# Copying turned tokens on two engines, new order strings, and earlier routing in a 32-image tower kernel

## What was changed

Of the eight pieces of the turned tokens, ScalarE copies four and VectorE the other four. `ORDER_0` and `ORDER_1` are new permutations of the same letters. The subtraction of the weights' means becomes a part of its own behind `token` of image 0. The routing is cut into `rate` (softmax, bias, group choice) and `rank` (expert ranks, one-hots, weights, counts): for images 0 to 29 they are interleaved with `att1` of the last two images, and for the last two images (6 of 96 columns) with `last` of image 31. The loads of the expert weights wait for the last uses of the tiles that they overwrite, not for the last image, and the expert table's matmuls move into `close`. Tiles of the routing move to other hosts accordingly.

```diff
+ORDER_RATE = "bbbbr" * 8 + "b" * 8
+ORDER_RANK = "bbbk" * 11 + "b" * 7
+ORDER_END = "l" * 6 + "c" * 19 + "l" * 4 + "c" + "l" * 4
...
     alone("token", 0)
+    alone("weights", 0)
     alone("first", 0)
...
-    alone("att1", NB - 2)
+    weave(ORDER_RATE, part("att1", NB - 2), part("rate", 0))
     weave(ORDER_0, part("middle", NB - 1), part("last", NB - 2))
-    alone("att1", NB - 1)
-    alone("last", NB - 1)
+    weave(ORDER_RANK, part("att1", NB - 1), part("rank", 0))
+    weave(ORDER_END, part("last", NB - 1), part("close", 1))
...
+        ROUTED = (slice(0, 3 * (NB - 2)), slice(3 * (NB - 2), NCOL))
...
+        def token_rows(cg, odd):
+
+            dst = h0[64 * (cg % 2):64 * (cg % 2) + 64, cg // 2, 1:T].rearrange("p (n r e) -> p e r n", r=4, e=2)
+            src = PS[64 * odd:64 * odd + 64, 5, :].rearrange("p (r q n) -> p r q n", r=4, q=4)
+            return dst[:, odd], src[:, :, cg, :]
...
-            sp.wait_ge(images_done, 1)
+            sp.wait_ge(qk0_proj.sem, qk0_proj.at(NB - 1, 8))
             sp.dma_start(ew1[:, :, :], a["ew1"]).then_inc(experts_loaded, 16)
+            sp.wait_ge(wo0_done.sem, wo0_done.at(NB - 1, 1))
             sp.dma_start(ew3, a["ew3"].rearrange("p c n -> p c n")).then_inc(experts_loaded, 16)
             sp.dma_start(ew2, a["ew2"]).then_inc(experts_loaded, 16)
...
+            def close(i):
+                pe.wait_ge(n3.done.sem, n3.done.at(NB - 1, 1))
+                pe.wait_ge(experts_loaded, 48)
+                for s, w in enumerate((ew1, ew3)):
+                    for b in range(2):
+                        for c in range(C):
+                            m = mm(PS[0:8, 2 * s + b, 0:512], n3.xn[:, c, 0:8], w[:, c, 512 * b:512 * (b + 1)],
+                                   c == 0, c == C - 1)
+                m.then_inc(table_hidden.sem, 1)
+                for _ in range(STRETCHES["close"] - 1):
+                    yield
+                pe.wait_ge(counts_ready, 2)
+                for k in range(2):
+                    m = mm(PS[:, 4, 0:NE], ones[0:TT, :], cnt[0:TT, k, :], k == 0, k == 1)
+                m.then_inc(counts_summed, 1)
+                yield
...
                 act.wait_ge(rec_turned.sem, rec_turned.at(i, 1))
                 for cg in range(4):
-                    for odd in range(2):
...
-                        cp = A(dst, src, ACT.Copy)
+                    cp = A(*token_rows(cg, 0), ACT.Copy)
                 cp.then_inc(n0.src_ready.sem, 1)
...
-                yield from idle(2)
+                yield
+                dve.wait_ge(rec_turned.sem, rec_turned.at(i, 1))
+                for cg in range(4):
+                    cp = V.tensor_copy(*token_rows(cg, 1))
+                cp.then_inc(h0_odd.sem, 1)
+                yield
...
+            def rate(k):
+                at = ROUTED[k]
...
+            def rank(k):
+                at = ROUTED[k]
...
+            def close(k):
+                yield from rate(k)
+                yield from rank(k)
+                yield
```

More of the change, by code:

```diff
@@ L91, in end @@
         assert self.n == self.per, (self.n, self.per)
[L104 to L109, removed]
+STRETCHES = {"token": 20, "weights": 1, "first": 30, "att0": 44, "middle": 45, "att1": 40, "last": 14,
+             "rate": 8, "rank": 11, "close": 20}
+LETTER = {"a": "att0", "m": "middle", "l": "last", "t": "token", "b": "att1", "f": "first",
+          "r": "rate", "k": "rank", "c": "close"}
+ORDER_0 = ("lmlmalmlaamaaamlmaammalammlaalaamlalmamlmllmmaammlttttttatammm"
+           "ttmamtaaaamatmmatmmtmmaammaaaamamtmatmamamamtamamtamttamamtam")
+ORDER_1 = ("fbfbfbfbffbbffffffbffbbbbbbbfffbbbbbbbbbbffbbbffbbbfbfbbffbffb"
+           "fbfbbfbb")
+ORDER_RATE = "bbbbr" * 8 + "b" * 8
+ORDER_RANK = "bbbk" * 11 + "b" * 7
+ORDER_END = "l" * 6 + "c" * 19 + "l" * 4 + "c" + "l" * 4
 def stretches(name, part):
@@ L129, in weave, with unused, part @@
         assert next(part, None) is None
+def unused(name):
+    def part(i):
+        for _ in range(STRETCHES[name]):
+            yield
+    return part
 def schedule(eng, parts):
@@ L352, in build_tower @@
         rec_turned = signal("rec_turned", 1)
+        h0_odd = signal("h0_odd", 1)
         qk0_proj = signal("qk0_proj", 10)
@@ L435, in build_tower @@
         N8 = NCOL * NE
[L436 to L439, removed]
+        lohif = lohi[:, :, :].rearrange("p a n -> p (a n)")
+        vxf = vx[:, :, :, :].rearrange("p t g d -> p (t g d)")
+        h0f = h0[:, :, :].rearrange("p c t -> p (c t)")
+        onehot = inside(qkf, 0, [NCOL, 2, NE])
+        prob = inside(qkf, 2 * N8, [NCOL, NE])
+        rivals = inside(qkf, 3 * N8, [NCOL, NE])
+        rt = inside(vxf, 0, [NCOL, NE])
+        rk = inside(y0f, 4 * T, [NCOL, NE])
+        gs, beat, tmp = [inside(t, 0, [NCOL, 4]) for t in (img, coef, h0f)]
+        r1 = lohif[0:TT, 0:NCOL]
+        weight = inside(lohif, 256, [NCOL, 2])
         group = inside(sqf, 0, [NCOL, 2, NE])
-        ge = inside(qkf, 0, [NCOL * 2, NE])
-        g4 = inside(qkf, 2 * N8, [3, NCOL, 4])
+        ge = inside(att, 0, [NCOL * 2, NE])
         flat = [t[:, :, :].rearrange("p n t -> p (n t)") for t in (h3, n1.cen, u1, qr)]
-        grw = inside(qkf, 0, [2, NCOL * 2, NE])
-        ohw = [inside(t, 0, [8, 64]) for t in flat[0:2]]
+        grw = inside(att, 0, [2, NCOL * 2, NE])
+        ohw = [inside(att, 4 * N8, [8, 64]), inside(flat[1], 0, [8, 64])]
         ohq = [inside(sqf, 2 * N8 + 512 * n, [8, 64]) for n in range(3)]
-        tanhs = [inside(y0f, 0, [8, HID + 1]), inside(att, N8, [8, HID + 1])]
-        u1f = flat[2]
+        tanhs = [inside(y0f, 0, [8, HID + 1]), inside(qkf, 2 * N8, [8, HID + 1])]
         oht = [t[:, 0:4 * TT] for t in flat[2:4]]
-        r1 = u1f[0:TT, 8 * TT:8 * TT + NCOL]
-        weight = inside(u1f, 8 * TT + NCOL, [NCOL, 2])
-        cnt = sb("cnt", [P, NE])
+        cnt = sb("cnt", [P, 2, NE])
         offs = sb("offs", [TT, NE])
         u8sb = [t[0:NE, :, :].rearrange("p c n -> p (c n)").rearrange("p (g n) -> p g n", g=NE)
-                for t in (wqk1, sw13)]
+                for t in (wqk1, wp1)]
         ew1 = wq0
@@ L461, in build_tower @@
         ew2 = ew2f[:, :].rearrange("p (g n) -> p g n", g=NE)
-        images_done = sem("images_done")
         experts_loaded = sem("experts_loaded")
@@ L678, in middle @@
                 yield from nothing("", STRETCHES["middle"] - 5)(i)
-            schedule(pool, {"token": token, "first": first, "att0": nothing("att0"), "middle": middle,
-                            "att1": att1, "last": nothing("last")})
+            schedule(pool, {"token": token, "weights": unused("weights"), "first": first, "att0": unused("att0"),
+                            "middle": middle, "att1": att1, "last": unused("last"), "rate": unused("rate"),
+                            "rank": unused("rank"), "close": unused("close")})
         @block.tensor
@@ L691, in _ @@
             pe.wait_ge(act_setup, SETUP_ACT)
[L693 to L697, removed]
             n_rec = pe.alloc_register("n_rec")
@@ L724, in layernorm, with weights @@
                     pe.wait_ge(nm.done.sem, nm.done.at(i, 1))
+            def weights(i):
+                for b, w in enumerate(centred):
+                    for c in range(C):
+                        m = mm(PS[:, b, 0:w.shape[2]], ones256[:, :], w[:, c, :], c == 0, c == C - 1)
+                    m.then_inc(weight_means, 1)
+                pe.wait_ge(weights_centred, len(centred))
+                yield
             def token(i):
@@ L745, in first @@
                 pe.wait_ge(n0.src_ready.sem, n0.src_ready.at(i, 1))
+                pe.wait_ge(h0_odd.sem, h0_odd.at(i, 1))
                 for c in range(C):
@@ L1110, in last @@
                 yield
[L1112 to L1125, removed]
+            def close(i):
[3 more added lines that the diff above has]
+                    for b in range(2):
+                        for c in range(C):
+                            m = mm(PS[0:8, 2 * s + b, 0:512], n3.xn[:, c, 0:8], w[:, c, 512 * b:512 * (b + 1)],
[8 more added lines that the diff above has]
+                yield
+            schedule(pe, {"token": token, "weights": weights, "first": first, "att0": att0, "middle": middle,
+                          "att1": att1, "last": last, "rate": unused("rate"), "rank": unused("rank"),
+                          "close": close})
             pe.wait_ge(u64_loaded, 32)
@@ L1208, in first @@
                 for cg in range(4):
-                    for odd in range(2):
-                        src = PS[64 * odd:64 * odd + 64, 5, :].rearrange("p (r q n) -> p r q n", r=4, q=4)[:, :, cg, :]
-                        dst = h0[64 * (cg % 2):64 * (cg % 2) + 64, cg // 2, 1:T]\
-                            .rearrange("p (n r e) -> p e r n", r=4, e=2)[:, odd]
-                        cp = A(dst, src, ACT.Copy)
+                    cp = A(*token_rows(cg, 0), ACT.Copy)
                 cp.then_inc(n0.src_ready.sem, 1)
@@ L1368, in last @@
                 yield
```

(98 more changed lines are left out.)

## The computation

```python
h = _L0_tok_ref(x, ...)                       # Haar analysis, bands weighed by softmax/sigmoid, synthesis
h = concatenate([cls_tok, h], axis=1)         # 257 tokens x 256 per image
h = h + _L0_attn_ref(_layernorm(h), ...)      # 16 heads of 64, 4 kv heads, window 128
h = h + _L0_ffn_ref(_layernorm(h), ...)       # fp8 linear layer
h = h + _L1_attn_ref(_layernorm(h), ...)      # 16 heads of 16, rotary positions
h = h + _L1_ffn_ref(_layernorm(h), ...)       # shared FFN + routed experts

# routing inside _L1_ffn_ref
scores = softmax(xf @ w_gate.T)
s = (scores + expert_bias).reshape(N, 4, 2)
top_groups = top_k(s.sum(-1), 2)              # 2 of 4 groups kept
topk_idx = top_k(masked, 2)                   # 2 of 8 experts
counts = bincount(topk_idx.reshape(-1), length=8)
routed_in = xf[flat_idx] * weights            # flat_idx = topk_idx.reshape(-1)
h = silu(grouped_mm(routed_in, w1, counts)) * grouped_mm(routed_in, w3, counts)
out = shared.at[flat_idx].add(grouped_mm(h, w2, counts))
```

## The kernel as it stood

| | before |
|---|---|
| time, median of 3 | 4728.94 us (4723.85 to 4747.61) |
| the profiled execution's own time | 4758.95 us |
| its span | 4757.1 us |
| PE busy | 4203.1 us (88%) |
| DVE busy | 2428.9 us (51%) |
| ACT busy | 1891.5 us (40%) |
| POOL busy | 753.0 us (16%) |
| mean granted TensorE clock | 0.934 |
| chain that ended last | PE 74%, DVE 11%, ACT 7%, issue 7% |

### Its profile

How to read it: one execution, slowest core, us unless ns; L and a number is a source line. 1 busy time by engine, 2 the same in 40 slices (tenths; PEclk the granted TensorE clock), 3 DMA queues, 4 the chain that set the end, 5 groups by cost and what they waited for, 6 DMA issues and landing times.

```text
span 4757.1 us, 94785 instructions
## 1 busy us (share of the span) xinstructions
PE 4203.1 (88%) x35061; PEld 3164.4 (67%) x35061; DVE 2428.9 (51%) x7052; ACT 1891.5 (40%) x4097; POOL 753.0 (16%) x1764
## 2 busy tenths in 40 slices
PE   3799999999999999999999999999999999998737
PEld 2566776766667777666677677667776766676525
DVE  3355546545555555455555554555555545554452
ACT  1344433444444444344444344444444434443201
POOL 2111111111111111111111111111111111110000
PEclk8899999999899999899999999899999989999766
DMA  2000000000000000000000000000000000000000
GB/s 75 3 4 6 5 3 6 6 6 6 3 6 6 6 3 6 6 5 4 6 6 6 3 6 6 3 6 6 6 3 6 6 6 3 3 4 3 3 31 1
DMA packets 19608, 33.75 MB, mean 7 GB/s; under 512 B 3194, under 2 KB 12896, under 8 KB 18624
## 3 DMA queue, kind: packets, MB, share of 16 engines
q1 hardware_dynamic: 10816, 19.88, 1.3%
q10 hardware_dynamic: 8448, 8.42, 0.7%
HBM read 19.80 MB, written 8.50 MB: 6 GB/s over the span
## 4 chain that ended last, share of the span: by engine, by line
PE 74%; DVE 11%; ACT 7%; issue 7%; DMA 0%; SPq 0%; POOL 0%; ACTq 0%; DVEq 0%; POOLq 0%
PE PS L687 73%; ACT t_h L1213 2%; DVE t_mtok L1575 2%; DVE t_mtok L1675 1%; ACT t_qk L1228 1%; DVE t_qr L1656 1%; DVE t_qk L1567 1%; DVE t_sq L1654 1%; ACT t_qk L1227 1%; ACT t_att L1338 1%; ACT t_qkb L1244 1%; ACT t_att L1259 1%; DVE t_qr L1658 1%; ACT t_qkb L1240 0%; DVE t_h L1720 0%
## 5 line engine op out<-in xcount | busy, mean ns | idle before, releaser
L1259 ACT ACTIVATE t_att<-PS 86x470 f32<-86x470 f32 x512 | 280.4, 554 | 346.3 <-PE PS L687 341.3
L1575 DVE TENSOR_REDUCE t_mtok<-PS 86x2 f32<-86x172 f32 (+2 forms) x768 | 311.8, 467 | 116.0 <-PE PS L687 116.0
L1675 DVE TENSOR_REDUCE t_mtok<-PS 128x2 f32<-128x512 f32 x512 | 330.2, 687 | 46.2 <-PE PS L687 25.5
L687 PE MATMUL PS<-t_qr,t_km 64*128 64x256 f32 x2048 | 333.2, 416 | 18.6 <-ACT t_att L1338 17.5
L1338 ACT ACTIVATE t_att<-PS 128x1024 f32<-128x1024 f32 x256 | 261.5, 1021 | 216.8 <-PE PS L687 216.1
L687 PE MATMUL PS<-t_qkb 128*128 128x256 bf16 (+3 forms) x2560 | 322.3, 255 | 9.0 <-DVE t_mtok L1675 1.4
L619 POOL TENSOR_TENSOR t_sq<-t_sq 128x258 f32<-128x258 f32 x256 | 173.4, 677 | 943.7 <-ACT t_sq L1229 923.2
L1303 ACT ACTIVATE t_qkb<-t_qr,t_headmask 128x256 bf16<-128x256 f32 x512 | 249.9, 506 | 170.6 <-DVE t_mtok L1675 153.3
L687 PEld LDWEIGHTS PS<-t_qk 64*86 64x86 f32 x3072 | 237.0, 166 | 100.9 <-issue 71.4
L687 PE MATMUL PS<-t_qk 64*86 64x214 f32 (+2 forms) x3072 | 296.0, 330 | 0.9 <-DVE t_z L1534 0.9
L687 PEld LDWEIGHTS PS<-t_qkb 128*86 128x86 bf16 (+2 forms) x2560 | 219.5, 115 | 113.5 <-issue 17.4
(11 more groups left out here) (329 smaller groups left out, 8675.7 us busy)
## 6 DMA issues: line engine op xcount, KB each, us to landing
t_img<-in_x SPq DMA_DIRECT2D x32, 256.0 KB, 3.0
out_tokens<-t_osb ACTq DMA_DIRECT2D x32, 172.0 KB
out_tokens<-t_osb ACTq DMA_DIRECT2D x32, 85.0 KB
t_wq<-in_wq SPq DMA_DIRECT2D x1, 1024.0 KB
t_wo<-in_wo SPq DMA_DIRECT2D x1, 1024.0 KB
t_wq<-in_ew SPq DMA_DIRECT2D x1, 1024.0 KB, 6.9
t_wo<-in_ew SPq DMA_DIRECT2D x1, 1024.0 KB, 9.0
t_ew<-in_ew SPq DMA_DIRECT2D x1, 1024.0 KB, 12.0
```

What stands on the lines that cost most here:

```text
L687: return pe.matmul(o, l, r, start=start, stop=stop, skip_group_check=loose)
L1259: A(pr0[:, h % 6, :], PS[0:TT, h % 2, 0:W0], ACT.Exp).then_inc(probs0.sem, 1)
L1575: m = V.tensor_reduce(mtok[0:TT, t, 96 + 2 * j:98 + 2 * j], PS[0:TT, b:b + 2, kc:kc + kn], axis=AX_X, op=ALU.max)
L1675: V.tensor_reduce(mtok1[:, :, h:h + 1], PS[:, 4 + h % 2, :].rearrange("p (t n) -> p t n", t=2), axis=AX_X, op=ALU.max).then_inc(rowmax1.se ...
```

## On the chip

Change in run time: -2.6%.

The kernel after took 4623.98 us (median of 4, 4612.44 to 4632.68), the kernel before in the same comparison 4738.19 us (median of 4, 4723.85 to 4747.61). The ratio is 0.974, with a 95% interval of 0.970 to 0.978: 114 us less.

A forecast was written before the change was run, and what follows sets the result against it. TensorE bounds the rounds, with its waits to be won; the tail is a serial chain in which it stands still. Tail 60 + start 8 + copies and orders 40 = 108 us off 4729 gives 4621 us, range 4575 to 4665.

The forecast's parts named there:

- 60 us for the tail: Behind the last logits: logits to summed counts take 17 us instead of 77, 60 us less.
- 8 us for the start: Image 0's band products, begun at 46.53, can start some 8 us sooner if weighed before the weights' means.
- 40 us for copies and order strings: Rounds: split copies win 50 us over 32 images, orders may spoil or win a little; 40 us counted together.
- forecast 17: Tail, last logits to counts: 14 us of ranking with an exponential, some 3 us of last image's work; tables run beside.
- VectorE has room under the last two `att1` parts: Last two att1 parts: 90 of 96 columns are ranked there, where VectorE was expected to have room.
- 65 small steps: Ranking 6 columns behind the last logits: about 0.2 us per step, 13 us, or 14 us with an exponential between.
- the last image's work ahead of the counts: Tail: some 3 us of the last image's gate and value work come ahead of the counts.
- The 24 rounds behind the counts: The 24 rounds behind the tail's counts: no change expected.
- TensorE's wait fall by about 1.6 us per image: Turned tokens: four copies per engine take 1.6 us, not 3.23; the 2.04 us wait shrinks about 1.6 us, 50 over 32 images.
- The way to the slower side: Rounds: new orders open two 2.3 us waits per round, 133 us more over 29 rounds, 4754 us; slower had chance 0.02.

## Afterwards

### Why the prediction was right

The forecast was 4621 us within 4575 to 4665 us; measured were 4623.98 us, and 4622.06 us in a second comparison. Its sum was 60 us for the tail, 8 us for the start and 40 us for copies and order strings.

**The main cause is the chain behind the last logits, cut short: 60 us, and 63.5 us with all that follows it to the end.** From the last logits to the counts' matmul 76.8 us had passed, one thing behind the other: 11.7 us for the rest of the last image, 12.95 us in which TensorE waited for the expert weights, 9.1 us of table matmuls, 2.7 us in which ScalarE copied the tables out and took the exponential for the ranking, and 40.4 us in which VectorE ranked all 96 token columns. Now 16.4 us pass, forecast 17: VectorE ranks 6 columns, and beside it TensorE multiplies tables whose weights are there. The routing moved and the weights fetched early, with the rest as before, took 64 us off (ratio 0.986, interval 0.980 to 0.992). With only the fetch put back to its late place in the kernel after, the counts came 7.3 us later, so 53 of the 60 us do not need the early fetch; what the early fetch would win alone was not measured. The forecast's step that VectorE has room under the last two `att1` parts is shown: with 13.0 and 24.2 us more of its work in the two stretches around them, TensorE's idle time there did not grow in that kernel (11.8 against 12.2 us and 25.5 against 25.5 us). The step that 65 small steps cost about 0.2 us each gave 14 us, and the trace has 14.3 us; the last image's work ahead of the counts was forecast at 3 us and took 2.1 us. The 24 rounds behind the counts were forecast unchanged; they took 3.1 us less, at a granted clock of 0.64 against 0.61.

**The turned tokens are the second cause, of like size.** Split copies alone took 67 us off (ratio 0.985, interval 0.979 to 0.991). The forecast had TensorE's wait fall by about 1.6 us per image; it fell from 2.04 to 0.50 us, by 1.5 us, and both engines copied at once in 1.6 us. What the forecast left out is the clock. At the end of the 2 us of standing still the granted clock had fallen to 0.5 for 3 to 4 us in 12 of 27 rounds, 0.75 us lost per round on average; with split copies it fell there in none of 27. So the 40 us for copies and strings together, 10 us less than the wait alone had given, was sized low: by 1.5 us of wait and 0.75 us of clock over 32 images the copies are worth some 70 us, an estimate that the 67 us of the copies alone bear out within a wide interval. The total does not show this clearly: executions of the kernel after ranged from 4603.75 to 4635.42 us in one comparison, and its medians lie 114 and 134 us below those of the kernel before in two comparisons, against 108 us in the forecast.

**The order strings count for nothing that was measured.** The forecast let them spoil or win a little. With the old strings put back into the kernel after, TensorE's idle time was 8.85 us per round, and with the new ones 8.97 us, and the two kernels timed side by side took 4631.35 and 4622.06 us, with overlapping intervals. The way to the slower side, two new waits of 2.3 us per round, did not come about; the longest wait of the rounds stayed the one for ScalarE's bf16 copies, 62.8 us before and 65.1 us after over some 30 rounds.

**The start** was forecast at 8 us: the band products began at 38.01, not at 46.53 us, and the first token mean, with its split copies, 10.1 us earlier.

The parts add up within their wide intervals. The copies alone (67 us), the routing with the early fetch alone (64 us) and the start by the traces (8.5 us without its split copies) make 140 us; no run has the start alone. The whole change without the new strings took 136 us off, and with them 114 us in one comparison and 134 us in another; the intervals of these overlap.

That the time came out within 3 us of the forecast is partly luck. The forecast took 108 us off a time of 4729 us; the kernel before had medians of 4738, 4759 and 4756 us in the three comparisons, and the change took off 114 and 134 us in the two that timed it. The base was too low and the gain too small, and the two offset each other.

### What to carry to other kernels

A serial stage at the end whose input is mostly ready earlier is worth cutting by data: run the part that is ready under the last stages in which its engine stands idle, and leave only the last slice behind the last input; the slice's cost is then its number of steps times that of a short step (65 at about 0.2 us here). Read first which engines the chain passes through: here the ranking also stood behind a weight fetch, through an exponential on a third engine. Where one engine's copies hold up TensorE and another engine is idle at that moment, halve them, and look at the clock behind the wait too: here 1.5 us of wait went, and with it 0.75 us of clock loss per round. Before a new instruction order is credited with a gain, put the old order back: the waits per round tell it with less noise than the total.

### What the runs showed of the hardware

Behind a stall of TensorE of about 2 us its granted clock was found at 0.5 for some 3 to 4 us, in 12 of 27 rounds of the kernel before and not in the others; behind one of 0.50 us at the same place it was found so in none of 27.

There were also long drops: in one round of the kernel before the clock stood at 0.50 for 17 us with TensorE fully busy (1971 to 1988 us into the execution). It began 6.7 us behind the end of another wait, of 1.5 us, for the addition into `h3`. Every drop of 10 us or more in these rounds began so, 5.6 to 6.9 us behind that wait: 9 in the 27 rounds of the kernel before, 6 in the kernel after, 12 with the copies split alone and 12 with the routing and weights moved alone. Why some rounds are hit and others with the same wait are not stays open. A drop of 17 us loses 8.5 us by the measure above, so six more of them are about 50 us. Which rounds are hit changes between executions of the same instructions: the rounds of the kernel before and of that with only the routing and weights moved are the same, and took 136.46 and 137.31 us on average.
